# Summing the experts on DVE, spreading the keys on ACT, and another order of items

## The chip, the cores and the metric

The kernel runs on one core of a Trainium2 chip. Times are microseconds on the device, from the start of the program to its end. The engines are called as the profile calls them: PE (TensorE, the matrix engine; its weight loads are PEld), DVE (VectorE), ACT (ScalarE), POOL (GpSimd) and SP, which issues the DMAs. Each takes its own instructions in order and waits for the others through semaphores.

## The reference

One block of a network on x of 16 sequences x 512 tokens x 128 features, float32: a linear-attention layer and a mixture of experts, each behind a layer normalization and with a residual.

```
x = x + attn(layernorm(x))      # k, q, v = short conv of x W + b; k, q normalized per head;
                                # 16 heads of 8; a weighted delta rule over chunks; o W_out + b
x = x + ffn(layernorm(x)):
    scores = softmax(x gate_w^T);  w = scores on the top 2 of 8 experts, else 0
    g, u = x experts_gate_up;  h = silu(g) * u
    out = sum over e of w[:, e] * (h_e down_e)              # 8 experts
    out = out + sigmoid(x shared_gate) * shared(x)          # a ninth, shared expert
```

In attention each chunk needs a triangular solve, `(I + tril(B K^T)) U = V - B W`, then the state update `W = W + K^T U` and outputs from two states (`W` and its weighted average).

## The kernel before

The work is cut into 16 steps (4 groups of 4 sequences, 4 segments of 128 tokens). A step's tile has 128 partitions, which are 4 sequences x 32 tokens, and NJ = 4 groups j of such tokens. Chunks of the solve are 16 tokens long.

A step is made of 167 items. Some are DVE's own (`ln1`, `conv`, `solve`), most involve several engines: PE multiplies into PSUM, ACT or DVE takes the result out, POOL prepares operands. The items, in the order of a step:

- `ln1`, `xn1`: layer normalization; `prep` 0 to 7: transposition `xT` (0), the four projections (1 to 4), the norms (5, L422) and their spreading to k and q (6, 7); `conv` 0 to 3 on DVE, behind which ACT squares k and q (L659); `mix` and `cross` 0 to 14: POOL builds the elementwise products of keys, L1083; `prep` 8 to 15: PE sums them over heads (the gram products, L433).
- `solve` 0 to 29: 15 columns of forward substitution, two DVE instructions each, L885 and L887, over all chunks at once. The first has 960 columns of work, the last 64. The first product that needs the solved values is `u0.0`.
- The recurrence over the four groups j: `keys` (transposed keys), `stage` (POOL copies keys and queries under masks, nine instructions, L1093 to L1095), `S`, `u0`, `w0`, `u1`, `w1`, `usum`, `rep`, `O`, `Z`.
- `osquare`, `osum`, `onorm`, `oT`, `xout`: output normalization, projection, residual into `x1`.
- `ln2`, `xn2`, `ffn` 0 to 44: transposition, logits, 15 pairs of gate and up product (DVE's `hid`, L994, multiplies them), `route`, then 12 down products: three per group j, for experts 0 to 3, 4 to 7 and the shared one. ACT takes each expert's 128 columns out of PSUM with its weight as scale, into `wsum` (L727, nine blocks of 128 columns for one j, two buffers by j).

The items of one step stand at the places of the table PLACES. A place divided by 167 gives the lag in turns, the remainder the position inside a turn, so that a turn of the loop works on up to four steps at once, and every engine walks through the same list of 167 items. The order is written out by hand. The first turns and the last three leave out items of steps that do not exist. The four turns of a trip of the loop are unrolled.

The two places around which the change lies:

- `combine` (POOL, L1114 to L1121): once ACT has scaled the last part of a group j, five additions fold the nine blocks: 4 + 4 blocks, 2 + 2, 1 + 1, the shared block and `x1`, and the two sums into `x1`. ACT may overwrite a `wsum` buffer when `combine` of two groups earlier is done (`y_ready`); the store of `x1` by SP waits for the last one.
- `keys`: PE transposes the keys of one j (L440), ACT copies them from PSUM to `KT` (L673), POOL spreads them into four blocks, each multiplied by a mask that keeps the 32 rows of one sequence (`KTb`, L1101). PE's `w` and `Z` products read `KTb`. PE's `u` products overwrite the PSUM that `KT` was read from, and wait for ACT's copy (`kt_sb`).

Of the kernel before, what the change touches and what calls it, by code (L numbers as in the profile page):

```python
# [8 lines left out]
ALU = mybir.AluOpType  # L9
# [37 lines left out]
def done(n):  # L47

    return n + (1 + PRIMED)
# [39 lines left out]
def per(items, who):  # L89
# [6 lines left out]
        solve=(141, 147, 155, 157, 158, 161, 167, 170, 173, 176, 177, 182, 186, 187, 188, 192, 195, 198, 199, 201,  # L96
        203, 207, 208, 210, 215, 219, 220, 222, 224, 226),
        usum=(236, 243, 287, 335),
        S=(225, 252, 286, 336),
        u1=(234, 254, 290, 338),  # L100
        ffn=(394, 398, 402, 408, 416, 417, 422, 423, 425, 426, 433, 437, 440, 442, 443, 448, 450, 451, 452, 455, 459,
        462, 464, 467, 468, 469, 473, 480, 483, 487, 493, 497, 499, 506, 512, 514, 517, 519, 524, 528, 531, 538, 539,
        545, 548),
        rep=(239, 261, 305, 341),
        stage=(175, 191, 248, 327),
        O=(245, 278, 318, 346),
        osquare=(348,),
        osum=(351,),
        onorm=(356,),
        w1=(238, 263, 296, 360),  # L110
        oT=(363,),
        xout=(367,),
        ln1=(35,),
        xn1=(39,),
        carry=(42,),
        keys=(212, 240, 260, 329),
        prep=(46, 49, 51, 61, 70, 86, 104, 107, 127, 131, 137, 142, 148, 150, 152, 154),
        ln2=(384,),
        xn2=(388,),
        Z=(247, 277, 307, 390),  # L120
        u0=(229, 244, 272, 331),
        conv=(63, 66, 75, 79),
        w0=(232, 251, 282, 333),
        inverse=(90,),
        mix=(95,),
        cross=(97, 98, 100, 101, 102, 112, 113, 122, 124, 126, 136, 143, 144, 145, 156),
        route=(466,),
# [47 lines left out]
def delta_rule_moe_block(nc, x, consts, split, weights, out):  # L175
    with ExitStack() as ctx:
# [69 lines left out]
        KT = sb("KT", P)  # L246
# [34 lines left out]
        wsum = sb("wsum", 2, E + 1, D)  # L281
        whole = hid.rearrange("p k t -> p (k t)")[:, 0:sum(SPLIT.values())]
# [9 lines left out]
        def count(name, engine):  # L292
# [8 lines left out]
        var2_ready, x2n_ready, ffn_dve, logits_off, mix_ready = (  # L301
            count(n, "dve") for n in ("var2_ready", "x2n_ready", "ffn_dve", "logits_off", "mix_ready"))
# [6 lines left out]
        xb_ready, gram_done, q_staged, k_spread, u_summed, y_ready = (  # L309
            count(n, "pool") for n in ("xb_ready", "gram_done", "q_staged", "k_spread", "u_summed", "y_ready"))  # L310
# [5 lines left out]
        d_prep, d_solve, d_rec, d_ffn, p_prep, p_ffn = (  # L316
            sem(n) for n in ("d_prep", "d_solve", "d_rec", "d_ffn", "p_prep", "p_ffn"))
# [70 lines left out]
        def _(pe):  # L388
# [92 lines left out]
            def state(n, s, j, h):  # L481
                pe.wait_ge(u_sb, done(n.at(2 * NJ, 2 * j + h)))
                pe.wait_ge(k_spread, done(n.at(NJ, j)))
# [123 lines left out]
        def _(act):  # L607
# [93 lines left out]
            def ffn(n, q):  # L701
# [17 lines left out]
                elif name == "down":  # L719
# [5 lines left out]
                    act.wait_ge(y_ready, done(n.at(NJ, j - 2)))  # L725
# [45 lines left out]
        def _(dve):  # L771
# [4 lines left out]
            dve.memset(silu[:, 1, :], 0.0)  # L776
            dve.memset(score[:, :, :], -1.0)
# [203 lines left out]
            def ffn(n, q):  # L981
                name, k, who = FFN[q]
                bank = ps_f[q % FFN_BANKS]
                if who != "dve":
                    return
                dve.wait_ge(ffn_ps, done(n.at(len(FFN), q)))
# [59 lines left out]
        def _(pool):  # L1046
# [4 lines left out]
            ffn_chain = Chain(pool, p_ffn, 4 * NJ)  # L1051
# [60 lines left out]
            def combine(n, u, j):  # L1112

                pool.wait_ge(ffn_act, done(n.at(per(FFN, "act"), 1 + FB + 3 * j + 2)))  # L1114
                w = wsum[:, j % 2]
                ffn_chain.start(n, 4 * j)
                ffn_chain.link(pool.tensor_tensor(w[:, 0:4, :], w[:, 0:4, :], w[:, 4:8, :], ALU.add))  # L1117
                ffn_chain.link(pool.tensor_tensor(w[:, 0:2, :], w[:, 0:2, :], w[:, 2:4, :], ALU.add))
                ffn_chain.step(pool.tensor_tensor(w[:, 0, :], w[:, 0, :], w[:, 1, :], ALU.add))
                ffn_chain.link(pool.tensor_tensor(w[:, E, :], w[:, E, :], x1[:, u, j, :], ALU.add))  # L1120
                pool.tensor_tensor(x1[:, u, j, :], w[:, 0, :], w[:, E, :], ALU.add).then_inc(y_ready, 1)  # L1121

            def body(n, s, items):
                for lag, item in items:
# [11 lines left out]
                    elif kind == "keys":  # L1136
                        spread(m, j)
# [84 lines left out]
```

## Time and profile before

| | us |
|---|---|
| median of three runs | 1581.49 (1578.87 to 1582.38) |
| profiled execution | 1582.61 |
| its span, first to last instruction | 1580.5 |

The page gives busy time as a union over an engine's instructions, so overlapping matmuls count once. A matmul's duration in the trace includes its way through the array; in a row of products the distance between two of them is shorter than the duration, and the chain of waits shows that distance. The granted clock is given as a share of full speed: 1.00 is 2.4 GHz, 0.50 is 1.2 GHz. The order of magnitude to keep in mind is a turn of about 90 us, repeated thirteen times with all four steps present.

### The profile page before, as it was taken

The numbers are of one execution on the slowest core, as the hardware profiler recorded it, in microseconds if no ns is written. First come the engines' busy times: TensorE is split into PE (matmuls) and PEld (weight loads), VectorE is DVE, ScalarE is ACT, GpSimd is POOL, SyncE is SP. The second block draws the span as 40 slices with busy tenths as digits, with TensorE's granted clock in tenths as the row PEclk, the third lists the DMA queues.
The fourth block names the chain that finished last, engine by engine and source line by source line (L and its number), as shares of the span: only waits on it lengthen the run. The fifth ranks groups of instructions, "written<-read, shape, count | busy, mean of one in ns | idle before, by whom it ended". The sixth has DMA issues, their size and how long they took to land.

```text
span 1580.5 us, 44148 instructions
## 1 busy us (share of the span) xinstructions
PE 1351.2 (85%) x16560; PEld 1026.4 (65%) x16560; DVE 1201.0 (76%) x2201; ACT 716.4 (45%) x1637; POOL 903.2 (57%) x1396
## 2 busy tenths in 40 slices
PE   2447698998979898998989899898989989898987
PEld 1134467676766767766676778567676767667776
DVE  4574879798797979779797978869797887977532
ACT  3122244555454554545445454535445454544354
POOL 0507457564656767455675746457575646567333
PEclk9997698999989999999989999899989999898989
DMA  3000000000000000000000000000000000000000
GB/s 144 0 8 1 1 2 9 7 2 15 2 15 2 15 2 2 15 4 15 2 15 2 2 16 2 15 4 15 2 6 11 2 15 2 8 2 8 2 8 7
DMA packets 5408, 16.26 MB, mean 10 GB/s; under 512 B 576, under 2 KB 576, under 8 KB 4800
## 3 DMA queue, kind: packets, MB, share of 16 engines
q1 hardware_dynamic: 5184, 13.28, 2.3%
q8 instruction: 139, 2.28, 0.6%
q14 instruction: 85, 0.70, 0.1%
HBM read 9.09 MB, written 4.19 MB: 8 GB/s over the span
## 4 chain that ended last, share of the span: by engine, by line
PE 63%; DVE 19%; issue 11%; ACT 4%; POOL 2%; DMA 1%; DVEq 0%; ACTq 0%; SPq 0%; POOLq 0%
PE ps_f L394 8%; PE ps_prep L433 8%; PE ps_f L395 7%; PE ps_f L396 7%; DVE X L887 6%; PE ps_b L450 4%; PE ps_b L492 4%; DVE tmp L885 3%; PE ps_f L564 3%; DVE cv L850 3%; PE ps_f L565 3%; PE ps_a L467 2%; PE ps_w L477 2%; PE ps_a L462 2%; PE ps_prep L394 2%
## 5 line engine op out<-in xcount | busy, mean ns | idle before, releaser
L994 DVE TENSOR_TENSOR hid<-silu,ps_f 128x512 f32<-128x512 f32 x240 | 163.7, 682 | 135.8 <-PE ps_f L396 106.2
L394 PE MATMUL ps_f<-x2T_high,w_low 128*128 128x512 f32 (+1 forms) x496 | 254.1, 512 | 3.6 <-issue 1.8
L1108 POOL TENSOR_TENSOR UF<-Uh 128x128 f32<-128x128 f32 x64 | 45.9, 718 | 333.9 <-ACT Uh L680 333.9
L885 DVE TENSOR_TENSOR tmp<-G,X 128x960 f32<-128x960 f32 (+14 forms) x240 | 216.6, 903 | 24.6 <-POOL G L1083 13.2
L887 DVE TENSOR_TENSOR X<-X,tmp 128x960 f32<-128x960 f32 (+14 forms) x240 | 219.5, 915 | 3.1
L727 ACT ACTIVATE wsum<-ps_f,mixw 128x128 f32<-128x128 f32 x576 | 163.9, 370 | 107.2 <-PE ps_f L565 86.4
L733 ACT ACTIVATE silu<-ps_f 128x512 f32<-128x512 f32 x240 | 142.8, 595 | 143.3 <-PE ps_f L396 99.9
L564 PE MATMUL ps_f<-w_all,hid 128*128 128x128 f32 x1024 | 202.4, 279 | 0.9 <-DVE hid L994 0.9
L565 PE MATMUL ps_f<-w_all,hid 128*128 128x128 f32 x1024 | 198.9, 276 | 0.0
L395 PE MATMUL ps_f<-x2T_low,w_high 128*128 128x512 f32 (+1 forms) x496 | 197.9, 399 | 0.0
L396 PE MATMUL ps_f<-x2T_high,w_high 128*128 128x512 f32 (+1 forms) x496 | 197.7, 399 | 0.0
L1101 POOL TENSOR_TENSOR KTb<-KT,c_all 128x512 f32<-128x512 f32 x64 | 66.8, 1044 | 180.9 <-ACT KT L673 180.9
L564 PEld LDWEIGHTS ps_f<-w_all,hid 128*128 128x128 f32 x1024 | 156.4, 193 | 5.2 <-issue 3.3
L565 PEld LDWEIGHTS ps_f<-w_all,hid 128*128 128x128 f32 x1024 | 156.5, 193 | 0.0
L433 PE MATMUL ps_prep<-G,c_all 128*128 128x480 f32 x256 | 141.5, 636 | 16.2 <-POOL G L1083 8.4
L1083 POOL TENSOR_TENSOR G<-X,K 128x480 f32<-128x480 f32 (+14 forms) x240 | 153.2, 675 | 1.5
L647 ACT COPY G<-ps_prep 128x480 f32<-128x480 f32 x128 | 71.7, 560 | 154.3 <-PE ps_prep L433 152.8
L1094 POOL TENSOR_TENSOR QX<-Q,c_all 128x128 f32<-128x128 f32 x256 | 141.4, 552 | 0.0
L1093 POOL TENSOR_TENSOR KX<-K,c_all 128x128 f32<-128x128 f32 x256 | 135.0, 527 | 0.0
L394 PEld LDWEIGHTS ps_f<-x2T_high,w_low 128*128 128x128 f32 (+1 forms) x496 | 92.4, 186 | 54.2 <-issue 34.3
L1117 POOL TENSOR_TENSOR wsum<-wsum 128x512 f32<-128x512 f32 x64 | 96.9, 1514 | 49.3 <-ACT wsum L727 49.2
L901 DVE TENSOR_TENSOR Wm<-ps_w,c_all 128x512 f32<-128x512 f32 x128 | 87.7, 685 | 47.7 <-PE ps_w L477 45.8
(130 smaller groups left out, 2726.7 us busy)
## 6 DMA issues: line engine op xcount, KB each, us to landing
xin<-in_x SPq DMA_DIRECT2D x16, 256.0 KB, 2.7
out_y<-x SPq DMA_DIRECT2D x16, 256.0 KB, 2.1
hid<-in_split SPq DMA_DIRECT2D x1, 1925.0 KB, 12.8
w_all<-in_weights SPq DMA_DIRECT2D x1, 1352.5 KB, 8.6
c_all<-in_consts SPq DMA_DIRECT2D x1, 1243.0 KB, 5.6
hid<-in_split SPq DMA_DIRECT2D x1, 256.0 KB, 5.8
```

The costliest lines, as they stand in the source:

```text
L394: pe.matmul(o, lhs[1], rhs[0], start=True, stop=False)
L395: pe.matmul(o, lhs[0], rhs[1], start=False, stop=False)
L396: return pe.matmul(o, lhs[0], rhs[0], start=False, stop=True)
L433: mm = pe.matmul(ps_prep[:, 0:GCOLS], blockones, G[:, r * GCOLS:(r + 1) * GCOLS], start=True, stop=True)
L564: pe.matmul(o, hid[:, e, cols], wdown[:, e, :], start=e % 4 == 0, stop=False, skip_group_check=True)
L565: mm = pe.matmul(o, hid[:, E + e // 2, cols], wdown[:, E + e, :], start=False, stop=e % 4 == 3, skip_group_check=True)
L727: ins = act.activation(wsum[:, j % 2, e, :], bank[:, (e % 4) * D:(e % 4 + 1) * D], ACT.Copy, scale=mixw[:, j, e:e + 1])
L733: act.activation(silu[:, k % 2, :], bank[:, :], ACT.Silu).then_inc(ffn_act, 1)
L885: solve_chain.step(dve.tensor_tensor(tmp[:, :, :, 0:m], over(Ts, 1, 2), over(Xu[:, :, :, s], 3, m), ALU.mult))
L887: ins = dve.tensor_tensor(Xu[:, :, :, s + 1:], Xu[:, :, :, s + 1:], tmp[:, :, :, 0:m], ALU.add)
L994: dve.tensor_tensor(hid[:, k, :], silu[:, k % 2, :], bank[:, :], ALU.mult).then_inc(ffn_dve, 1)
L1083: pool.tensor_tensor(G[:, OFF[s]:OFF[s] + NCH * m].rearrange("p (c t) -> p c t", c=NCH), Bc[:, :, s + 1:], over(Kc[:, :, s], 2, m), ALU.mu ...
```

## The change

Three edits come together.

1. The nine blocks of a group are summed by one `tensor_reduce` on DVE, over the nine blocks at a stride of 128 words, into a new tile `ysum`; POOL adds `ysum` to `x1`. DVE waits for ACT's last scaling of the group and for POOL's addition of the group before (one `ysum`); POOL waits for DVE; ACT's wait for a free `wsum` buffer is now for the reduction (`y_summed`).
2. `KTb` is zeroed once at the start. ACT copies the transposed keys straight into it, four copies of 32 partitions each, into the block of their sequence. The mask product on POOL and its semaphore go. ACT waits for `Z` of two groups earlier, as POOL did; PE's `w` products wait for `kt_sb`.
3. PLACES is new: 167 items at other places. In positions of a turn, before and after: `solve` 0 at 141 and 113, `solve` 29 at 59 and 23 of the next turn; norms (`prep` 5) at 86 and 58; `xn1` at 39 and 8, `prep` 0 at 46 and 20, `prep` 1 to 3 at 49, 51, 61 and 26, 31, 35; `ln2`, `xn2` at 50, 54 and 27, 29; `u0.0` at 62 and 25; `conv` at 63 to 79 and 43 to 50; down products of one step from position 5 to 47 and from 151 to 24 of the next turn; `stage` 1 at 24 and 36; `xout` at 33 and 1.

```diff
             def keys(n, j):
                 act.wait_ge(k_ps, done(n.at(NJ, j)))
-                act.wait_ge(k_spread, done(n.at(NJ, j - 1)))
-                act.copy(KT[:, :], ps_a[:, 0:P]).then_inc(kt_sb, 1)
+                act.wait_ge(z_ps, done(n.at(NJ, j - 2)))
+                for b in range(GB):
+                    r = slice(CT * b, CT * (b + 1))
+                    ins = act.copy(KTb[r, j % 2, b, :], ps_a[r, 0:P])
+                ins.then_inc(kt_sb, 1)
...
-                    act.wait_ge(y_ready, done(n.at(NJ, j - 2)))
+                    act.wait_ge(y_summed, done(n.at(NJ, j - 2)))
...
+            dve.memset(KTb[:, :, :, :], 0.0)
...
+                elif name == "down" and k % 3 == 2:
+                    j = k // 3
+                    dve.wait_ge(ffn_act, done(n.at(per(FFN, "act"), turn(FFN, q))))
+                    dve.wait_ge(y_ready, done(n.at(NJ, j - 1)))
+                    dve.tensor_reduce(ysum[:, :], wsum[:, j % 2].rearrange("p e d -> p d e"), AX.X, ALU.add).then_inc(y_summed, 1)
...
-            def spread(n, j):
-                pool.wait_ge(z_ps, done(n.at(NJ, j - 2)))
-                pool.wait_ge(kt_sb, done(n.at(NJ, j)))
-                pool.tensor_tensor(KTb[:, j % 2], over(KT[:, :], 1, GB), over(batchmask, 2, P), ALU.mult).then_inc(k_spread, 1)
...
             def combine(n, u, j):
-                pool.wait_ge(ffn_act, done(n.at(per(FFN, "act"), 1 + FB + 3 * j + 2)))
-                w = wsum[:, j % 2]
-                ffn_chain.start(n, 4 * j)
-                ffn_chain.link(pool.tensor_tensor(w[:, 0:4, :], w[:, 0:4, :], w[:, 4:8, :], ALU.add))
-                ffn_chain.link(pool.tensor_tensor(w[:, 0:2, :], w[:, 0:2, :], w[:, 2:4, :], ALU.add))
-                ffn_chain.step(pool.tensor_tensor(w[:, 0, :], w[:, 0, :], w[:, 1, :], ALU.add))
-                ffn_chain.link(pool.tensor_tensor(w[:, E, :], w[:, E, :], x1[:, u, j, :], ALU.add))
-                pool.tensor_tensor(x1[:, u, j, :], w[:, 0, :], w[:, E, :], ALU.add).then_inc(y_ready, 1)
+                pool.wait_ge(y_summed, done(n.at(NJ, j)))
+                pool.tensor_tensor(x1[:, u, j, :], x1[:, u, j, :], ysum[:, :], ALU.add).then_inc(y_ready, 1)
```

## Rows read from the trace of the kernel before

**Rows 1.** Busy times of the page: engine, busy us (share of the span), instructions.
```profile
PE 1351.2 (85%) x16560; PEld 1026.4 (65%) x16560; DVE 1201.0 (76%) x2201; ACT 716.4 (45%) x1637; POOL 903.2 (57%) x1396
```

**Rows 2.** Chain of waits in one turn: start us, us, what.
```profile
835.31 0.65 PE ps_prep L422 x16
```

**Rows 3.** Windows of one turn: length, busy us of each engine, granted clock, DMA.
```profile
835.31:864.65 29.34, 29.34 (x355) 21.00 (x356) 19.81 (x44) 14.39 (x27) 22.85 (x41) 1.00 0.01 2
864.65:911.73 47.08, 41.47 (x446) 33.63 (x444) 42.88 (x74) 21.71 (x60) 31.59 (x43) 0.93 0.02 8
911.73:925.18 13.45, 11.25 (x244) 8.25 (x243) 12.49 (x22) 8.09 (x17) 2.35 (x3) 1.00 0.06 21
```

**Rows 4.** Waits of PE in that turn: total us, times, longest.
```profile
PE ps_prep L394 <- DVE xT_low L834: 2.9, 1, 2.9
```

**Rows 5.** Window behind PE's idle time, with the granted clock.
```profile
813.50:822.40 8.90, 8.05 (x55) 6.10 (x55) 7.79 (x24) 2.32 (x5) 4.96 (x8) 0.52 0.18 59
```

**Rows 6.** Timeline in the solve stretch: start us, us, engine and instruction.
```profile
885.47 1.79 POOL L1117 TENSOR_TENSOR wsum<-wsum 128x512 f32<-128x512 f32 x1
886.17 1.71 DVE L887 TENSOR_TENSOR X<-X,tmp 128x576 f32<-128x576 f32 x1
```

**Rows 7.** Groups of solve instructions, whole (page) and by form: busy us, mean ns.
```profile
L885 DVE TENSOR_TENSOR tmp<-G,X 128x960 f32<-128x960 f32 (+14 forms) x240 | 216.6, 903 | 24.6 <-POOL G L1083 13.2
L887 DVE TENSOR_TENSOR X<-X,tmp 128x960 f32<-128x960 f32 (+14 forms) x240 | 219.5, 915 | 3.1
L887 DVE TENSOR_TENSOR X<-X,tmp 128x960 f32<-128x960 f32 x16 | 18.7, 1166 | 0.5
L887 DVE TENSOR_TENSOR X<-X,tmp 128x832 f32<-128x832 f32 x16 | 26.0, 1624 | 0.1
L887 DVE TENSOR_TENSOR X<-X,tmp 128x64 f32<-128x64 f32 x16 | 4.2, 264 | 0.0
```

**Rows 8.** Groups of GpSimd's and ACT's operations that go, and of a staging.
```profile
L1117 POOL TENSOR_TENSOR wsum<-wsum 128x512 f32<-128x512 f32 x64 | 96.9, 1514 | 49.3 <-ACT wsum L727 49.2
L1118 POOL TENSOR_TENSOR wsum<-wsum 128x256 f32<-128x256 f32 x64 | 57.8, 902 | 5.0
L1119 POOL TENSOR_TENSOR wsum<-wsum 128x128 f32<-128x128 f32 x64 | 39.3, 614 | 5.0
L1120 POOL TENSOR_TENSOR wsum<-wsum,x 128x128 f32<-128x128 f32 x64 | 34.3, 536 | 0.0
L1121 POOL TENSOR_TENSOR x<-wsum 128x128 f32<-128x128 f32 x64 | 33.1, 517 | 5.0
L1101 POOL TENSOR_TENSOR KTb<-KT,c_all 128x512 f32<-128x512 f32 x64 | 66.8, 1044 | 180.9 <-ACT KT L673 180.9
L673 ACT COPY KT<-ps_a 128x128 f32<-128x128 f32 x64 | 17.4, 272 | 10.4 <-PE ps_a L440 10.4
L1094 POOL TENSOR_TENSOR QX<-Q,c_all 128x128 f32<-128x128 f32 x256 | 141.4, 552 | 0.0
```

**Rows 9.** Groups of DVE's reductions, by form.
```profile
L924 DVE TENSOR_REDUCE osum<-UX 128x64 f32<-128x512 f32 x16 | 11.0, 685 | 13.6 <-ACT UX L690 13.6
L963 DVE TENSOR_REDUCE lsum<-lexp 128x4 f32<-128x32 f32 x16 | 2.9, 179 | 0.0
```

**Rows 10.** Waits of the whole run, PE for the key spread.
```profile
PE ps_w L477 <- POOL KTb L1101: 1.3, 2, 0.8
```

**Rows 11.** Chain of the same turn, lengths of PE's products.
```profile
850.74 0.23 PE ps_f L394
857.99 0.81 PE ps_prep L433 x2
```

**Rows 12.** Groups of DVE's operations that change legs, by form.
```profile
L994 DVE TENSOR_TENSOR hid<-silu,ps_f 128x512 f32<-128x512 f32 x240 | 163.7, 682 | 135.8 <-PE ps_f L396 106.2 <-ACT silu L733 28.0
L817 DVE TENSOR_SCALAR x2n<-x,mv,rstd 128x128 f32<-128x128 f32 x64 | 26.0, 466 | 0.6
```

**Rows 13.** Windows of the filling turns, the first.
```profile
0.00:90.00 90.00, 28.81 (x53) 9.95 (x53) 48.73 (x70) 21.23 (x29) 22.23 (x42) 1.00 0.15 63
```

More of the change, by code:

```diff
@@ L95 @@
 PLACES = dict(
[L96 to L119, printed above, removed]
@@ new lines @@
+        520, 525),
+        xout=(335,),
+        solve=(113, 117, 124, 131, 132, 134, 135, 136, 140, 147, 153, 154, 155, 158, 159, 160, 161, 164, 169, 171,
+        172, 174, 176, 179, 180, 181, 182, 185, 188, 190),
+        ln1=(3,),
+        xn1=(8,),
+        prep=(20, 26, 31, 35, 44, 58, 75, 81, 104, 110, 115, 118, 123, 126, 127, 129),
+        carry=(22,),
+        u0=(192, 209, 244, 286),
+        ln2=(361,),
+        w0=(195, 221, 255, 289),
+        xn2=(363,),
+        u1=(197, 227, 261, 305),
@@ new lines @@
+        S=(199, 220, 268, 306),
+        usum=(201, 206, 253, 304),
+        stage=(143, 203, 219, 300),
+        w1=(204, 235, 273, 313),
+        rep=(205, 234, 276, 311),
+        keys=(165, 207, 238, 269),
+        conv=(43, 45, 49, 50),
+        O=(213, 250, 288, 316),
+        Z=(218, 251, 278, 315),
+        mix=(56,),
+        cross=(59, 64, 70, 72, 74, 78, 79, 80, 87, 89, 95, 96, 103, 114, 130),
+        inverse=(63,),
+        route=(439,),
+        osquare=(317,),
+        osum=(319,),
@@ L128 @@
+        onorm=(323,),
+        oT=(333,),
 )
@@ L300, in delta_rule_moe_block @@
             count(n, "dve") for n in ("s_sb", "w_sb", "ux_sb", "z_sb", "o_summed", "o_normed", "x1_ready"))
[L301 to L302 removed]
+        var2_ready, x2n_ready, ffn_dve, logits_off, mix_ready, y_summed = (
+            count(n, "dve") for n in ("var2_ready", "x2n_ready", "ffn_dve", "logits_off", "mix_ready", "y_summed"))
         prep_act, squares, v_silu, inverse_spread, kt_sb, u_sb, o_sb, o_squared, o_root, oT_sb = (
@@ L307, in delta_rule_moe_block @@
             count(n, "act") for n in ("ffn_act", "exp_done", "std_ready", "std2_ready", "xT_high", "x2T_high"))
-        xb_ready, gram_done, q_staged, k_spread, u_summed, y_ready = (
-            count(n, "pool") for n in ("xb_ready", "gram_done", "q_staged", "k_spread", "u_summed", "y_ready"))
+        xb_ready, gram_done, q_staged, u_summed, y_ready = (
+            count(n, "pool") for n in ("xb_ready", "gram_done", "q_staged", "u_summed", "y_ready"))
         prep_ps, k_ps, u_ps, s_ps, w_ps, rep_ps, o_ps, z_ps, oT_ps, xo_ps, ffn_ps = (
@@ L314, in delta_rule_moe_block @@
                                      "oT_ps", "xo_ps", "ffn_ps"))
-        d_prep, d_solve, d_rec, d_ffn, p_prep, p_ffn = (
-            sem(n) for n in ("d_prep", "d_solve", "d_rec", "d_ffn", "p_prep", "p_ffn"))
+        d_prep, d_solve, d_rec, d_ffn, p_prep = (
+            sem(n) for n in ("d_prep", "d_solve", "d_rec", "d_ffn", "p_prep"))
         def prime(eng, who):
@@ L482, in state @@
                 pe.wait_ge(u_sb, done(n.at(2 * NJ, 2 * j + h)))
-                pe.wait_ge(k_spread, done(n.at(NJ, j)))
+                pe.wait_ge(kt_sb, done(n.at(NJ, j)))
                 if j == 0 and h == 0:
@@ L983, in ffn @@
                 bank = ps_f[q % FFN_BANKS]
-                if who != "dve":
-                    return
-                dve.wait_ge(ffn_ps, done(n.at(len(FFN), q)))
+                if who == "dve":
+                    dve.wait_ge(ffn_ps, done(n.at(len(FFN), q)))
                 if name == "x2T":
@@ L1135, in body @@
                         stage(m, u, sm, j)
-                    elif kind == "keys":
-                        spread(m, j)
                     elif kind == "usum":
```

13 lines of the change are left out of this document (3 added, 10 removed).

## The prediction

> **What bounds the kernel now.** I read the busy times first. No engine is full: PE is at 85% of the span, DVE at 76%, POOL at 57%, ACT at 45% [rows 1]. So the limit has to be found inside one turn of the loop over the sixteen steps. The chain of waits gives the first corner: in each turn it passes through ACT's squares into PE at the norms (L422), and then stays on PE for a long stretch [rows 2]. The other two corners are the first and the last solve instruction. The windows give each engine's work in the three legs [rows 3]:
>
> - Leg A, from the norms to the first solve instruction: 29.3 us, PE busy in all of it, DVE in 19.8. PE sets the pace.
> - Leg B, from the first to the last of the 30 solve instructions: 47.1 us, DVE busy in 42.9. DVE sets the pace, and PE stands still for `xn` and then 2.9 us for `xT_low` [rows 4]. Behind that idle time PE's granted clock is 0.52 for 8.9 us, which is the lower of its two levels [rows 5]; most of this is hidden, because DVE is still solving.
> - Leg C, from the last solve to the next norms: 13.5 us, DVE busy in 12.5 (the convolution).
>
> The turn is 89.9 us. GpSimd matters only through DVE. In leg B a solve instruction of 576 columns takes 1.71 us while GpSimd's 512-column addition, itself stretched to 1.79 us, runs beside it [rows 6]. Alone it would be near 0.78 us: on the line through the 64-column form (264 ns) and the 960-column form (1166 ns) a column costs 1.007 ns [rows 7]. A turn has two instructions of each size 64m, m = 1 to 15: 7680 columns, of which 960 are paid with the 64-column form. On the line that is 2 x (15 x 0.264 + 6720 x 0.001007) = 21.5 us. Measured are (216.6 + 219.5) / 16 = 27.3 us [rows 7]. So 5.8 us of a turn is solve time lost to GpSimd; with the short copies and normalizations that stretch in the same way I take 7.3 us.
>
> The Trainium skill (SBUF — State Buffer, section Who interferes with whom) states this as a rule: a DVE instruction with two SBUF inputs and a GpSimd instruction that reads SBUF exclude each other for a whole instruction, and a `tensor_reduce` never takes part. The pair of 1.71 and 1.79 us agrees with the first half; that a reduction stays out of it no row here shows.
>
> **The expert sum.** It removes five GpSimd additions per group of tokens, 1.51 + 0.90 + 0.61 + 0.54 + 0.52 = 4.08 us, four times a turn = 16.3 us, and leaves one addition of about 0.52 us [rows 8]. GpSimd is not what ends a leg, so this is worth only what it does to DVE. It adds four reductions of 1152 columns to DVE. From 512 columns in 685 ns and 32 in 179 ns a column costs 1.054 ns, so one is 0.685 + 640 x 0.001054 = 1.36 us [rows 9]. Below that bound nothing speaks; above, the worst rate of a solve form (832 columns in 1.62 us, 1.95 ns each) [rows 7] would make it 2.2 us, because the inner stride is 128 words. I take 1.36, the same operation's rate: 5.4 us a turn on DVE, of which three fall into leg B and one into leg C; 2.2 us each would add 3.4 a turn. Each reduction waits for ACT's last scaling of its group and for GpSimd's addition of the group before; solve instructions and `xn` are queued behind it. In this leg DVE is behind PE, which waits for it twice, so PE's products and ACT's scalings are done when DVE comes to the sum, and I cost these waits at nothing; uncovered, a wait costs one ACT scaling of 128 columns, whose nearest row is the copy of 128 columns, 0.27 us [rows 8]. ACT in turn now waits for the reduction of two groups earlier instead of GpSimd's addition, and that is done earlier.
>
> The Trainium skill speaks against this part (VectorE: DVE Perf Modes, section Rules for kernel authors): it says to expect the lowest rate from `tensor_reduce` on a hot path and to consider restructuring. The reductions' 1.054 ns a column agree, they are no faster than the solve's 1.007. Read alone, without what GpSimd gives back below, the rule would make each turn 4.6 us and the run some 60 us longer than my sum.
>
> **The keys.** GpSimd loses the spread, 1.04 us four times a turn [rows 8]; PE waited for it 1.3 us in the whole run [rows 10], so nothing comes back there. ACT makes four copies of 32 rows instead of one of 128: 4 x 0.27 - 0.27 = 0.8 us more each, 3.2 us a turn, on an engine that is 45% busy. What waits behind it is PE's `u` product, which needs the last copy. For keys 2 and 3 several products lie between; for keys 1 only the logits product of about 0.6 us. Cost between 0 and 0.7 us a turn; I take 0, since ACT's copies begin right behind the transposition. A gain is bounded by the 1.3 us. The one new memset of the blocks lies at the start, beside the first loads.
>
> **The order.** The new order moves five things across my corners. Positions are those of the two lists.
>
> Leg A. Between the norms and the first solve PE no longer has one up product and one gram product, and has one key transposition more. From the chain a product is 3 x 0.23 = 0.70 us and a gram 0.81 us [rows 11]; the transposition I estimate at 0.1 us. 29.3 - 0.70 - 0.81 + 0.1 = 27.9 us.
>
> Leg B. Out of it go the second normalization, its statistics and its `x2n` (four instructions of 0.47 us that overlap [rows 12]; estimate 1.5 us for each half), and the scores' copy `ST` (0.7, the length of a `hid`); into it come one `hid` (0.68) [rows 12] and three reductions (4.1). Net +1.1 us. Against it stands what GpSimd gives back: it is busy 31.6 us in this leg [rows 3]; of that go the additions (16.3), two key spreads (2.1) and one `stage` that moves behind the last solve (nine instructions of about 0.5, 4.7 [rows 8]), and some 1.9 come in. A third is left. So of the 7.3 us lost I let 4.6 come back (ends: 0 and 7.3). 47.1 + 1.1 - 4.6 = 43.6 us.
>
> Leg C. Here the new order puts, between the last solve and the convolution, the fourth reduction (1.4), the second normalization (3.0) and `ST` (0.7), all on DVE: 13.5 + 5.0 = 18.5 us. It also puts three of the four projections, the scores and the transposition of `x2n` there on PE. In the new leg B PE has less to do than DVE, stands still ahead of the last solve for longer than the 2.9 us of now, and enters leg C at the lower clock. Now that stretch is 8.9 us at 0.52 and hidden; in leg C PE and DVE hand over to each other, and it is not. Full price 8.9 x 0.48 = 4.3 us, none if PE is not slowed. I take half: 20.6 us.
>
> **Sum.** 27.9 + 43.6 + 20.6 = 92.1 us against 89.9: +2.2 us a turn, for thirteen turns in which every stage is present, +28 us. The filling turns gain: twelve solve instructions move from the second turn into the first, where DVE is idle for 41 of 90 us [rows 13]; at 0.9 us they could give 10.9, I take 5. The last sum is 4.08 us of GpSimd now and 1.36 + 0.52 then, some 2 us. Net +21 us. The profiled execution is 1582.6 us (span 1580.5, 2.1 around it), 1.1 over the median: forecast 1603 us.
>
> **Rivals.**
>
> 1. *The exclusion of GpSimd pays more than the reductions cost* (faster). Nearly every removed addition gives DVE its time back, and a reduction, with one operand to read, is not held up: 6.5 of the 7.3 us come back, and PE, fed by its down products ahead of `xT_low`, keeps its clock. Legs 27.9 + 41.7 + 18.5 = 88.1, -1.8 a turn: 1582.6 - 23 - 7 = 1552 us. For it: DVE's own total is neutral (5.4 added, 4.6 to 7.3 given back), and the new list puts five down products between `xn` and its transposition. Against it: PE still waits at the last solve. It decides from about 5.5 us given back, if the clock holds too. Chance 0.36. This is also what the Trainium skill's rule on the shared read interface (SBUF — State Buffer, above) would have, as far as it goes.
> 2. *The lower clock costs its full price and returns ahead of the norms* (slower still). Legs 27.9 + 43.6 + 22.8, and 1 us lost in the next leg A: 95.3, +5.4 a turn: 1646 us. The late key copy would add to it. Chance 0.12.
> 3. *The terms cancel* (no change). With 5.5 us back and a quarter of the clock's price the turn is 90.4, and the fill pays the rest: 1582 us. Chance 0.09.
>
> My forecast's case has 0.43, with its own range of 1586 to 1632 us.
>
> **How the numbers follow.** A measurement of this kernel can tell about 0.2% from no change, 3 us. Faster: rival 1, 0.36. Same: rival 3, 0.09. Slower: the forecast and rival 2, 0.55. With nothing given back and the clock's full price the turn would be 27.9 + 48.2 + 22.8 = 98.9 us and the time 1693; with all 7.3 us back and no price 87.3 us and 1542. Both ends need every unknown on one side, so the range is cut to 1548 and 1642 us, which takes in rivals 1 and 3 and ends just short of rival 2.
>
> **What would show it.** In the profile after: the reduction at 1.3 to 1.4 us, 64 times, and ACT's copies of keys 256 times at about 0.27 us; solve forms of 576 and 832 columns down from 1.5 to 1.6 us toward 0.8 to 1.1; PE waiting for the last solve ahead of the first `u` of a step, a wait that does not exist now; a stretch at a granted clock near 0.5 right behind it. If that wait is missing, or PE's clock stays up through leg C, the forecast is wrong in its third leg and rival 1 has come in. If the solve forms stay long, the loss to GpSimd was not the additions'. If the turn is equal and the total not, fill and drain decided.

## The result, and the profile after

The changed kernel takes 1596.8 us (1595.0 to 1600.1, four runs) against 1580.2 us of the kernel before on the same chip (1578.7 to 1582.4). The ratio is 1.0106, 95% interval 1.0082 to 1.0131. The forecast was 1603 us and slower, with 1548 to 1642 as its range. The profiled execution after took 1595.0 us, 1.9 of it around the span.

The busy times of the page after, to set beside [rows 1]: GpSimd has lost 312.6 us, ACT has gained 53.6, and DVE has kept its total although it has taken over the sums.

```profile
span 1593.2 us, 44028 instructions
PE 1351.6 (85%) x16560; PEld 1023.7 (64%) x16560; DVE 1197.4 (75%) x2266; ACT 770.0 (48%) x1829; POOL 590.6 (37%) x1076
```

The groups of the page after: line, engine, operation, form and count, then busy us and mean ns of one, then the idle time before them and what ended it. The two solve lines (L889, L891) answer to the first two of [rows 7], L1000 is the new reduction, L1117 what is left on GpSimd, L675 the copies of the keys.

```profile
L889 DVE TENSOR_TENSOR tmp<-G,X 128x960 f32<-128x960 f32 (+14 forms) x240 | 180.2, 751 | 20.7 <-POOL G L1091 13.2 <-DVE X L891 0.5
L891 DVE TENSOR_TENSOR X<-X,tmp 128x960 f32<-128x960 f32 (+14 forms) x240 | 168.3, 701 | 4.6 <-issue 0.8
L1000 DVE TENSOR_REDUCE ysum<-wsum 128x128 f32<-128x1152 f32 x64 | 136.5, 2132 | 16.6 <-ACT wsum L730 16.6
L675 ACT COPY KTb<-ps_a 32x128 f32<-32x128 f32 x256 | 65.1, 254 | 35.2 <-PE ps_a L440 32.9
L1117 POOL TENSOR_TENSOR x<-x,ysum 128x128 f32<-128x128 f32 x64 | 36.0, 562 | 380.7 <-DVE ysum L1000 380.7
```

The solves take (180.2 + 168.3) / 16 = 21.8 us a turn against 27.3, practically the 21.5 of the undisturbed line. The reduction takes 2.13 us, not 1.36.

The windows of one turn cut as in [rows 3]: length, busy us of PE, PEld, DVE, ACT and POOL, granted clock, DMA. The legs are norms to first solve, first to last solve, last solve to next norms.

```profile
750.18:779.21 29.03, 29.03 (x351) 21.11 (x351) 19.08 (x43) 15.46 (x33) 20.23 (x37) 0.94 0.01 2
779.21:820.69 41.48, 36.59 (x429) 29.72 (x427) 37.95 (x64) 20.89 (x60) 11.50 (x19) 1.00 0.01 2
820.69:842.14 21.45, 16.44 (x239) 11.90 (x239) 16.96 (x38) 11.19 (x23) 4.99 (x12) 0.84 0.08 27
```

Leg B has lost 5.6 us and GpSimd's work in it 20; leg C has grown by 8.0, and its granted clock has gone from 1.00 to 0.84. What happens at its head is in the timeline of PE and of DVE (start us, us, instruction, in brackets the idle time before it):

```profile
820.93 0.46 PE L462 MATMUL ps_a<-c_all,X 128*128 128x128 f32 x2 [3.54 <-DVE X L891]
824.99 0.80 PE L462 MATMUL ps_a<-c_all,X 128*128 128x128 f32 x2 [2.51 <-DVE Wm L905]
829.76 0.47 PE L394 MATMUL ps_prep<-xT_high,w_low 128*128 128x512 f32 x1
```

```profile
820.60 2.19 DVE L1000 TENSOR_REDUCE ysum<-wsum 128x128 f32<-128x1152 f32 x1
822.72 0.86 DVE L809 BATCH_NORM_STATS2 stat<-x 128x6 f32<-128x128 f32 x4
824.24 0.69 DVE L905 TENSOR_TENSOR Wm<-ps_w,c_all 128x512 f32<-128x512 f32 x1
```

PE stands still 3.5 us for the last solve, works for 1.5 us, stands still again for `Wm`, which is queued on DVE behind the fourth reduction and the statistics, and then runs at half speed: the same two products take 0.80 us instead of 0.46, while the granted clock is 0.50. Only at 829.76 is a projection back at 0.47 us. Windows of that stretch, with the granted clock third from the end:

```profile
822.50:825.00 2.50, 0.01 (x1) 0.01 (x1) 2.31 (x12) 0.61 (x2) 0.45 (x1) 0.50 0.26 97
825.00:827.00 2.00, 2.00 (x12) 1.30 (x13) 1.13 (x5) 0.37 (x1) 0.00 (x0) 0.50 0.44 141
827.00:829.70 2.70, 2.70 (x14) 2.52 (x13) 0.10 (x1) 0.69 (x1) 2.60 (x7) 0.57 0.00 0
```

In the waits of the whole run (engine and tile waited for; us in total, times, longest) the first stood at 2.0 us before and the third at 15.0. The first line below is the wait of before, the other three are those of after:

```profile
PE ps_a L462 <- DVE X L887: 2.0, 1, 2.0
PE ps_a L462 <- DVE X L891: 53.3, 16, 3.9
PE ps_prep L422 <- ACT sq L659: 35.4, 16, 7.0
PE ps_a L462 <- DVE Wm L905: 23.0, 17, 2.5
```

**Where the 12.7 us of the span are.** I took the start of the norms and of the first and the end of the last solve in all sixteen turns from the timelines. From the third norms to the last one, 13 turns, the kernel before takes 1180.5 us and the one after 1201.7: +21.2 us, or 1.6 a turn. The first two turns lose 6.7 us (169.8 to 163.1), and what follows the last norms 1.9 (199.5 to 197.5). The typical turn of before is 89.9 to 90.7 us as forecast, but two of the thirteen take 94.1 and 94.2 us: where the loop jumps back the chain has 3.8 us in which PE waits for nothing that the profile shows ("issue"). The mean over turns 4 to 13 is 91.0 before (legs 29.3, 47.9, 13.8) and 92.6 after (28.6, 42.2, 21.8). All turns and legs given for the experiments are such means of the profiled execution.

### The profile page after: what moved, and what is told of

Read it like the earlier page. It is cut to its first block, busy times and chain, and to the rows that moved or that the text cites. A ratio compares the mean times of both kernels' runs of the same rounds, so it can differ in the third digit from the quotient of the medians.

```text
span 1593.2 us, 44028 instructions
## 1 busy us (share of the span) xinstructions
PE 1351.6 (85%) x16560; PEld 1023.7 (64%) x16560; DVE 1197.4 (75%) x2266; ACT 770.0 (48%) x1829; POOL 590.6 (37%) x1076
## 4 chain that ended last, share of the span: by engine, by line
PE 62%; DVE 16%; issue 14%; ACT 5%; POOL 2%; DVEq 1%; ACTq 0%; POOLq 0%
PE ps_f L394 8%; PE ps_prep L433 7%; PE ps_f L395 7%; PE ps_f L396 7%; DVE X L891 4%; PE ps_b L492 4%; PE ps_b L450 4%; DVE tmp L889 3%; PE ps_a L467 3%; PE ps_a L462 3%; PE ps_w L477 3%; PE ps_f L564 2%; PE ps_f L565 2%; DVE cv L854 2%; PE ps_prep L428 2%
## 5 line engine op out<-in xcount | busy, mean ns | idle before, releaser
L394 PE MATMUL ps_f<-x2T_high,w_low 128*128 128x512 f32 (+1 forms) x496 | 249.0, 502 | 2.5 <-issue 1.5
L1110 POOL TENSOR_TENSOR UF<-Uh 128x128 f32<-128x128 f32 x64 | 30.5, 477 | 479.5 <-ACT Uh L683 479.5
L889 DVE TENSOR_TENSOR tmp<-G,X 128x960 f32<-128x960 f32 (+14 forms) x240 | 180.2, 751 | 20.7 <-POOL G L1091 13.2
L1117 POOL TENSOR_TENSOR x<-x,ysum 128x128 f32<-128x128 f32 x64 | 36.0, 562 | 380.7 <-DVE ysum L1000 380.7
L891 DVE TENSOR_TENSOR X<-X,tmp 128x960 f32<-128x960 f32 (+14 forms) x240 | 168.3, 701 | 4.6 <-issue 0.8
L564 PEld LDWEIGHTS ps_f<-w_all,hid 128*128 128x128 f32 x1024 | 156.2, 193 | 13.5 <-issue 8.6
L1000 DVE TENSOR_REDUCE ysum<-wsum 128x128 f32<-128x1152 f32 x64 | 136.5, 2132 | 16.6 <-ACT wsum L730 16.6
L462 PE MATMUL ps_a<-c_all,X 128*128 128x128 f32 x256 | 64.6, 339 | 84.7 <-DVE X L891 53.3
L1101 POOL TENSOR_TENSOR KX<-K,c_all 128x128 f32<-128x128 f32 x256 | 129.4, 505 | 0.0
L1102 POOL TENSOR_TENSOR QX<-Q,c_all 128x128 f32<-128x128 f32 x256 | 128.1, 500 | 0.0
L462 PEld LDWEIGHTS ps_a<-c_all,X 128*128 128x128 f32 x256 | 49.1, 217 | 118.4 <-issue 63.5
```

The source lines that it names most:

```text
L394: pe.matmul(o, lhs[1], rhs[0], start=True, stop=False)
L462: mm = pe.matmul(ps_a[:, 0:P], X[:, v, 0, j, :], minus_ident, start=True, stop=fresh, skip_group_check=True)
L564: pe.matmul(o, hid[:, e, cols], wdown[:, e, :], start=e % 4 == 0, stop=False, skip_group_check=True)
L889: solve_chain.step(dve.tensor_tensor(tmp[:, :, :, 0:m], over(Ts, 1, 2), over(Xu[:, :, :, s], 3, m), ALU.mult))
L891: ins = dve.tensor_tensor(Xu[:, :, :, s + 1:], Xu[:, :, :, s + 1:], tmp[:, :, :, 0:m], ALU.add)
```

## The experiments

Twelve kernels ran, each beside the kernel before on the same chip.

### One part at a time

`sum_alone`: the kernel before, only the expert sum changed. The diff of the change's `combine` belongs to it. `ysum` shares a tile with ACT's squares here, so they have one more wait (`y_ready`); in the trace no wait of the squares ends with it, all end with DVE's convolution.

```diff
+        ysum = sq[:, 1, 3 * P:4 * P]
...
+                act.wait_ge(y_ready, done(n.at(NJ, -2 * NJ - 1)))
...
+                    dve.tensor_reduce(ysum[:, :], wsum[:, j % 2].rearrange("p e d -> p d e"), AX.X, ALU.add).then_inc(y_summed, 1)
```

> The kernel before with the expert sum alone moved to the DVE reduction; the keys' spread and the order stay as before (ysum lies in a part of sq that is free then). My theory: the reductions measured 2.13 us each in the kernel after, and in this order all four lie between the first and the last solve, where DVE sets the pace: +8.5 us a turn, against 5 to 7 us of solve and copy time that GpSimd no longer takes. So +1.5 to +3.5 us a turn, 1600 to 1630 us, and the solve total falls from 27.3 toward 23 us a turn. Rival, the solves are long for a reason other than the additions: their time stays near 27 us and the run is about 1581 + 14 x 8.5 = 1700 us. Second rival, the sum is a gain and only the order loses: below 1577 us.

`keys_alone`: the kernel before, only the keys changed (the diff of the change's `keys` and `spread`).

> The kernel before with the keys' edit alone: ACT writes the four blocks, GpSimd has no spread. My theory: ACT's three extra copies are hidden and GpSimd loses 1.04 us four times a turn, two of them beside solves: 1568 to 1582 us. Rival, the last of the four copies comes late for the next product on PE: 0.7 us a turn, 1585 to 1595 us.

`edits_old_order`: the kernel after with the PLACES of the kernel before.

> The kernel after with the old order of items: both edits, no reordering. My theory: the sum of the two single edits, 1590 to 1620 us, with the last solve still ahead of its reader (no PE wait for X of over 5 us in the whole run). Against the kernel after (1597) it tells what the order is worth: if the order loses time in the third leg, as the forecast had it, this kernel is faster than 1590; if the order is what makes room for the reductions, it is slower than 1600.

`order_keys`: the kernel after with the sum back on GpSimd (the diff of `combine` undone).

> The kernel after with the expert sum back on GpSimd: new order and new keys, old sum. My theory: the turn loses 4 x 2.13 = 8.5 us of reductions and gets back 5 to 7 us of solve time lost to GpSimd's additions, the second normalization no longer stands behind a reduction: 1.5 to 3.5 us a turn less than the kernel after, 1550 to 1580 us. Rival, the order was made for the reduction: GpSimd's chain of five additions (4.1 us) delays usum and stage behind it, PE waits for them, and the time is at or above the 1597 us of the kernel after.

| kernel | sum on | keys by | order | us | ratio to before, 95% | turn (legs) |
|---|---|---|---|---|---|---|
| before | GpSimd | GpSimd | old | 1580.2 | | 91.0 (29.3, 47.9, 13.8) |
| sum_alone | DVE | GpSimd | old | 1634.0 | 1.0318 to 1.0358 | 94.8 (29.5, 51.8, 13.6) |
| keys_alone | GpSimd | ACT | old | 1588.8 | 1.0046 to 1.0073 | 91.6 (29.8, 48.7, 13.2) |
| edits_old_order | DVE | ACT | old | 1629.3 | 1.0290 to 1.0321 | 94.9 (29.8, 51.8, 13.3) |
| order_keys | GpSimd | ACT | new | 1603.7 | 1.0129 to 1.0160 | 93.5 (28.6, 43.0, 21.9) |
| after | DVE | ACT | new | 1596.8 | 1.0082 to 1.0131 | 92.6 (28.6, 42.2, 21.8) |

The order alone was not tried: with the old keys GpSimd's `usum` of group 1 stands ahead of its spread for group 1 and waits for a product that needs that spread.

What follows. In the old order the sum costs 54 us, 4 above the range that I expected, and 40 beside the keys on ACT (`edits_old_order` against `keys_alone`). In the new order, against `order_keys`, it is a gain of 6 to 7, at the edge of what can be told (the intervals of the two ratios touch). The order costs 15 us with GpSimd's sum and gives back 32 with DVE's. `edits_old_order` took 9 us more than the range that I expected for it; by its own sign (slower than 1600) the order is what makes room for the reductions. The expectation for `order_keys` failed too, and its time is the rival's: the order pays only together with the reduction, and even then this kernel stays above the 1580.2 us of before. No one part of this change has a price of its own.

The reason that the rival gave for `order_keys` is not in its trace. PE waits for GpSimd's `usum` (`UF`) 6.3 us in the whole run, as in the kernel after. What is longer is the solves, (217.6 + 213.0) / 16 = 26.9 us a turn against 21.8, and with them PE's wait for the last one, 67.0 us against 53.3:

```profile
L888 DVE TENSOR_TENSOR tmp<-G,X 128x960 f32<-128x960 f32 (+14 forms) x240 | 217.6, 907 | 20.4 <-POOL G L1086 13.2
L890 DVE TENSOR_TENSOR X<-X,tmp 128x960 f32<-128x960 f32 (+14 forms) x240 | 213.0, 888 | 5.2
PE ps_a L461 <- DVE X L890: 67.0, 16, 4.7
```

Why the sum is so much cheaper in the new order was not tested by itself. Three things differ in the traces with the keys on ACT: three reductions lie between the solves instead of four (2.1 us a turn), the reductions wait 16.6 us for ACT in the whole run instead of 39.5, and the solves give back 5.1 us a turn instead of 3.8.

The reason in the old order is plain in leg B, where all four reductions lie and DVE sets the pace: 4 x 2.14 = 8.6 us come in, and the solves give back 27.3 - (191.7 + 183.3) / 16 = 3.9, and the three short copies of the leg some 1.6 (together 2.15 us in before, here 0.17 to 0.20 each); the leg grows by 3.4 in its typical turn (47.1 to 50.4). These are the solve and reduction groups of `sum_alone`, columns as above:

```profile
L887 DVE TENSOR_TENSOR tmp<-G,X 128x960 f32<-128x960 f32 (+14 forms) x240 | 191.7, 799 | 26.3 <-POOL G L1089 13.2 <-issue 6.3 <-DVE X L889 0.5
L889 DVE TENSOR_TENSOR X<-X,tmp 128x960 f32<-128x960 f32 (+14 forms) x240 | 183.3, 764 | 2.6
L998 DVE TENSOR_REDUCE sq<-wsum 128x128 f32<-128x1152 f32 x64 | 136.8, 2138 | 40.1 <-ACT wsum L729 40.1
```

The keys are no free move: the rival held, +9 us. In the waits of `keys_alone` PE waits for the last of ACT's four copies 33 times, up to 0.5 us:

```profile
PE ps_a L461 <- ACT KTb L674: 12.9, 33, 0.5
```

In the kernel after the same wait is 6.2 us in the whole run.

### The reduction's stride, and the clock

`sum_contig`: the kernel after, `wsum` stored so that the nine terms of a sum lie beside each other.

```diff
-        wsum = sb("wsum", 2, E + 1, D)
+        wsum = sb("wsum", 2, D, E + 1)
-                        ins = act.activation(wsum[:, j % 2, e, :], ...
+                        ins = act.activation(wsum[:, j % 2, :, e], ...
-                    dve.tensor_reduce(ysum[:, :], wsum[:, j % 2].rearrange("p e d -> p d e"), AX.X, ALU.add)
+                    dve.tensor_reduce(ysum[:, :], wsum[:, j % 2], AX.X, ALU.add)
```

> The kernel after with wsum stored column by column (128 x 9): ACT writes its scaled blocks with a stride of 9 words, the reduction reads its 1152 inputs in order. My theory: the 2.13 us of a reduction come from the inner stride of 128 words; in order it takes the 1.36 us of the forecast, DVE gets 0.77 us back four times a turn, all of it on the path (three between the solves, one ahead of Wm at the head of the third leg): -2.5 to -3.1 us a turn, 1557 to 1566 us. Rival, the stride is not what costs (a reduction of 9 at a time is simply slow): it stays at 2.1 us and the time at 1597. Second rival, the stride moves to ACT: its scalings get longer by more than 0.2 us each, the reductions wait for them and the time is not below 1590.

It took 1556.4 us, ratio 0.9811 to 0.9848: 40 us less than the kernel after, the term as expected. Its reduction, and ACT's scalings, which now write with the stride; the last line is the scalings of the kernel after:

```profile
L1000 DVE TENSOR_REDUCE ysum<-wsum 128x128 f32<-128x1152 f32 x64 | 86.2, 1347 | 22.0 <-ACT wsum L730 21.9
L730 ACT ACTIVATE wsum<-ps_f,mixw 128x128 f32<-128x128 f32 x576 | 177.8, 486 | 61.9 <-PE ps_f L565 60.8 <-PE ps_f L569 1.0
L730 ACT ACTIVATE wsum<-ps_f,mixw 128x128 f32<-128x128 f32 x576 | 162.7, 373 | 66.5 <-PE ps_f L565 65.0 <-PE ps_f L569 1.3
```

1.35 us: the forecast's 1.36 was the price of a reduction that reads in order. ACT's scaling, 373 ns in the kernel after, is 486 here; the reductions' wait for it grows only from 16.6 to 21.9 us in the whole run.

`contig_old_order`: the same layout in `sum_alone`.

> The kernel before with the sum's edit alone (1634 us in its strided form) and the column-by-column wsum; the keys and the order as before. My theory: leg B was 47.1 + 3.4 us with four reductions of 2.14 us; with 1.36 us each it gets 3.1 back: +0.3 us a turn and 6 us for the turns in which the loop jumps, 1580 to 1592 us, so the sum's edit is worth nothing in the old order even when it is cheap. Rival, the reductions' waits for ACT's scalings (40 us in the strided form) make the difference: 1605 to 1625 us. Second rival, it is a gain: below 1575 us.

1587.8 us, ratio 1.0026 to 1.0052, as expected: even at 1.35 us a reduction the sum is worth nothing in the old order (turn 91.9, legs 29.5, 48.7, 13.7).

`filler`: the kernel after, with products that nothing reads where PE waits for the last solve.

```diff
+                    pe.wait_ge(kt_sb, done(n.at(NJ, j)))
+                    if j == 0:
+                        for _ in range(10):
+                            pe.matmul(ps_a[:, P:2 * P], ident, minus_ident, start=True, stop=True)
                     pe.wait_ge(solved, done(n.at(1)))
-                    pe.wait_ge(kt_sb, done(n.at(NJ, j)))
```

> The kernel after with ten products of 128 columns more on PE (some 2.2 us at the higher clock; into columns of ps_a that nothing reads) while PE waits for the last solve, ahead of the first u of a step. My theory: the granted clock then stays at its higher level at the head of the third leg (now 0.50 to 0.57 for 7 us behind 3.5 us of standing still), and the third leg loses about 2 us: 26 to 35 us off, 1562 to 1575 us. Rival, that stretch is held by the hand-over between PE, ACT and DVE and not by PE's speed: clock up, time within 5 us of 1597. Second rival, ten products are not enough or come too early: the clock falls as before and the time is the same or up to 10 us longer.

1585.9 us (12 runs, 1577.1 to 1592.4; ratio 1.0014 to 1.0043): 11 us less than the kernel after, not 26 to 35. In the profiled execution the thirteen turns take only 2.9 us less, and the rest lies ahead of them and behind. `contig_filler` has both edits:

> Both of the two edits, the column-by-column wsum and the ten products. If each theory holds and they add up: 4.5 to 5 us a turn less than the kernel after, 1530 to 1545 us, below the kernel before. With the shorter reductions the last solve comes sooner, so PE's wait is 1.2 us rather than 3.5 and the ten products are up to 1 us too long; in that case the sum falls short and the time is 1545 to 1560. If the filler does nothing it equals the column-by-column kernel.

1529.8 us, ratio 0.9671 to 0.9696, as if both theories held and added up: 26.6 us less than `sum_contig`. But `filler` alone had missed its expectation, so they don't add up that simply: the ten products are worth 11 us beside the long reduction and 27 beside the short one. The timelines of PE at the head of leg C tell the two apart. The added products stand in line L461, where the profile counts two instructions for each. First `filler`, then `contig_filler`:

```profile
810.53 2.40 PE L461 MATMUL ps_a<-c_all 128*128 128x128 f32 x20
814.12 0.49 PE L465 MATMUL ps_a<-c_all,X 128*128 128x128 f32 x2 [1.20 <-DVE X L894]
818.36 0.80 PE L465 MATMUL ps_a<-c_all,X 128*128 128x128 f32 x2 [2.67 <-DVE Wm L908]
```

```profile
783.63 2.40 PE L461 MATMUL ps_a<-c_all 128*128 128x128 f32 x20
785.87 0.39 PE L465 MATMUL ps_a<-c_all,X 128*128 128x128 f32 x2
789.08 0.49 PE L465 MATMUL ps_a<-c_all,X 128*128 128x128 f32 x2 [1.74 <-DVE Wm L908]
```

In `filler` PE still stands 2.67 us for `Wm`, and its clock is at the lower level behind that (0.80 us for the two products); in `contig_filler` the second wait is 1.74 us and the clock stays up, as it does in leg C of eleven of the thirteen turns. To see whether it is the second wait, `filler_both` fills it too, with the long reduction kept:

```diff
+                if j == 0 and h == 1:
+                    for _ in range(8):
+                        pe.matmul(ps_a[:, P:2 * P], ident, minus_ident, start=True, stop=True)
                 pe.wait_ge(w_sb, done(n.at(2 * NJ, c - 1)))
```

> The kernel after (strided wsum) with idle PE time filled at both places of the turn's head: ten products before the wait for the last solve and eight more (1.9 us) before the second u, which waits 2.7 us for Wm. With the first ten alone the granted clock was still 0.50 behind the second wait, and 10 us came off; with the shorter reductions, where the second wait is 1.7 us, it stayed at 1.00. My theory: the clock falls for the second wait here, so filling that one too keeps it at 1.00 and the third leg gets 2 us shorter than with the first ten: 1555 to 1566 us. Rival, it was the shorter reduction and not the clock that moved the third leg in the combined kernel: 1580 to 1590 us, as with the first ten alone.

1568.7 us, ratio 0.9899 to 0.9933: 28 us less than the kernel after, 17 less than `filler`, 3 above the range that I gave. The two windows at the head of its leg C, to be set against the 0.50 to 0.57 of the kernel after:

```profile
806.92:811.00 4.08, 3.56 (x53) 2.92 (x53) 3.89 (x11) 1.35 (x3) 0.45 (x1) 1.00 0.12 44
811.00:815.00 4.00, 3.78 (x36) 2.92 (x39) 2.05 (x7) 1.64 (x3) 2.21 (x6) 1.00 0.32 92
```

The clock stays at 1.00 through leg C in eleven of the thirteen turns; in the mean a leg C has 0.5 us at the lower clock, where `filler` has 4.5 and the kernel after 7.9. Products that nothing reads, put only where PE stood still, take 28 us off the run. The lower clock of leg C is thereby shown to be on the path. Its price is 1.7 us a turn: in the profiled execution the thirteen turns take 22.4 us less than in the kernel after, and leg C goes from 21.8 to 20.1; the rest of the 28 lies ahead of the thirteen turns and behind.

### Who stands ahead of Wm

`contig_filler_move` puts the last down product with its reduction, and the second normalization's statistics, behind the first `w`; `contig_move` is the same without the ten products.

```diff
+for late in ((3, ("ffn", 44)), (2, ("ln2", 0))):
+    ORDER.remove(late)
+    ORDER.insert(ORDER.index((1, ("w", 0, 0))) + 1, late)
```

> The combined kernel (wsum column by column, ten products) with the last down product and its reduction, and the second normalization's statistics, moved in every engine's list behind the first w of a step. DVE then makes the first Wm at once instead of behind 1.35 + 1.4 us of reduction and statistics, and PE's second u waits for it no longer (1.7 us a turn now): 13 x 1 to 1.7 us off, 1508 to 1518 us. Rival, the normalized x2n, that much later, becomes what PE waits for, or the moved products fall on PE where it has no idle time: no change from 1530 or up to 10 us more.

> The same move without the ten products. My theory of the clock: PE still stands 2 to 3 us before the first u, but no longer before the second, and the low stretch at the head of the third leg gets shorter or goes: 1515 to 1535 us. If the clock falls all the same, 1540 to 1556 us, and the ten products are worth some 27 us here as they were before the move.

1565.0 us (0.9881 to 0.9932) and 1581.1 us (1.0001 to 1.0031), 35 and 25 us more than without the move, far outside both expectations: the theory that only `Wm` matters fell, and the rival's wait came at more than three times the price that it allowed. In `contig_move` the granted clock falls to 0.50 in every leg C, in eight of the thirteen turns twice. The wait for `Wm` is gone from PE's first rows in `contig_filler_move`, and a longer one has come, for the normalized tokens, 3.1 us a turn in the mean:

```profile
PE ps_f L549 <- DVE x2n L827: 49.5, 16, 4.0
```

`contig_filler_late` therefore moves the product and its reduction alone, to behind the normalization:

```diff
+ORDER.remove((3, ("ffn", 44)))
+ORDER.insert(ORDER.index((2, ("xn2", 0))) + 1, (3, ("ffn", 44)))
```

> The combined kernel (wsum column by column, ten products) with only the last down product and its reduction moved behind the second normalization; its statistics stay ahead of the first Wm. In the move that took the statistics along (1565 us) PE waited 3.4 us a turn for x2n. My theory: that wait came from the statistics and the reduction standing ahead of x2n; here x2n is as early as in the combined kernel, and the first Wm no longer stands behind the reduction: 0.8 to 1.4 us off a turn, 1512 to 1520 us. Rival, the reduction, which then waits for ACT's last scaling, holds up ST, UX and Wm that are queued behind it on DVE, and PE waits for one of them: 1530 to 1560 us.

1512.5 us, ratio 0.9557 to 0.9583, at the low end of what was expected: the best kernel here, 4.3% below the kernel before and 5.3% below the one after. Its turn is 87.4 us (28.1, 40.5, 18.7), and the clock is 1.00 in leg C of all thirteen turns. Of the 17 us that it takes less than `contig_filler`, 8.5 lie in the thirteen turns, the rest ahead of them and behind. The same place in its timelines, PE and then DVE:

```profile
780.69 0.94 PE L574 MATMUL ps_f<-w_all,hid 128*128 128x128 f32 x6
781.60 0.49 PE L467 MATMUL ps_a<-c_all,X 128*128 128x128 f32 x2
```

```profile
780.85 0.69 DVE L910 TENSOR_TENSOR Wm<-ps_w,c_all 128x512 f32<-128x512 f32 x1
781.66 1.12 DVE L826 TENSOR_SCALAR x2n<-x,mv,rstd 128x128 f32<-128x128 f32 x4
782.69 1.35 DVE L1005 TENSOR_REDUCE ysum<-wsum 128x128 f32<-128x1152 f32 x1
784.27 0.69 DVE L904 TENSOR_TENSOR ST<-ps_b,c_all 128x512 f32<-128x512 f32 x1 [0.23 <-PE ps_b L452]
```

The real down product now fills the wait for `Wm`, and the reduction runs where DVE stood idle ahead of `ST` (3.4 us in the kernel after).

## Why the prediction was right, and which terms were not

The direction and the places held: +1.6 us a turn where +2.2 was forecast, legs 28.6, 42.2 and 21.8 where 27.9, 43.6 and 20.6 stood, leg B shorter, leg C longer, with the new wait and the lower clock in it. But two terms were off by some 3 us a turn each, and they cancel. So the direction came out right by luck. `sum_contig` is this change with the reduction at the price that the forecast put into its sum, and it runs in 1556.4 us: faster than before, and close to the 1552 of rival 1, although the clock still falls in its leg C (20.7 us). At its own price for the reduction, then, the change is a gain; the kernel after is slower than before by the 0.77 us more that each reduction takes.

- **The reduction, 1.36 us: mis-sized.** It measured 2.13, near the upper bound of 2.2, and for the reason named there, the inner stride: read in order it takes 1.35. That the bound itself came so close is chance: its rate, 1.95 ns a column, is that of a solve instruction stretched by GpSimd (the same form takes 1.03 us in the kernel after), which says nothing of a reduction's stride. I chose between ends far apart by the operation (the reductions of [rows 9], which read in order) where the access pattern decided. That is 0.77 us four times a turn, 3.1 us; `sum_contig` gives 40 us for it. The Trainium skill (SBUF — State Buffer, section Door 1: The DMA port swizzle) says that consecutive accesses to one 16-byte line of the memory run at full bandwidth and that each access which crosses to a new line pays a penalty. The trace agrees in kind (0.79 us more for 1152 reads 512 bytes apart), and so does ACT, whose writes 36 bytes apart take 486 instead of 373 ns; how long a line is no run here shows.
- **What GpSimd gives back, 4.6 us: mis-sized the other way.** All of it came. In leg B of the turns shown the solves fall from 13.5 + 14.1 to 10.8 + 10.7 us (6.1), `xn` and the scaling of `o` by 0.5, and the copies of 36 and 4 columns that stay in the leg from 0.70 and 0.23 to 0.18 and 0.17 (0.6): 7.2 us, at the upper end of 7.3. Another 1.5 us fell in the second normalization, which has moved to leg C (its copy of 4 columns from 1.22 to 0.17, `x2n` from 1.55 to 1.11). This half of rival 1 came in. The reductions, for their part, are not drawn into it: all 64 lie between 2.08 and 2.19 us, and in `sum_alone` a GpSimd multiplication of 128 columns that lies wholly within one takes 0.42 us, its undisturbed length. That agrees with the second half of the rule that the prediction cited from the Trainium skill (SBUF — State Buffer, section Who interferes with whom), for which it had no row. `order_keys` shows whose the solves' part is: with the additions back on GpSimd they are at 26.9 us a turn. The short copies stay short there (0.17 to 0.30 us), so their part came with the order as well.
- **The keys, nothing (0 to 0.7 us): the upper end held**, in the old order 0.6 us a turn in the mean, 9 us in the run. In the new order the edit was not measured by itself; PE's wait for the last copy is 0.4 us a turn there.
- **Leg C, 18.5 us and half the clock's price: right in kind.** The new PE wait for the last solve came (3.3 us a turn), the granted clock is 0.50 to 0.57 behind it for 7 us, and the price, 4.3 x 1/2, measured 1.7. With it and 0.8 us more for the fourth reduction the leg would be 21.0; the other 0.8 of its 21.8 I can't place. What I had not seen is the second wait, for `Wm` behind the fourth reduction and the statistics. With the first wait filled it still brings the clock down (`filler` against `filler_both`). PE does not always enter the leg at the lower clock, as I had it: in seven of the thirteen turns the clock falls only in leg C, up to 1.9 us behind the last solve. The second wait has a price of its own: moving the last down product and its reduction out of the way of `Wm` brought another 17 us (`contig_filler_late`).
- **Leg A, 27.9 us: between two kinds of turn.** In eight of the thirteen turns the lower clock comes back at the norms, as rival 2 had it, and leg A takes 29.0 us at 0.94; in five it takes 27.5 at 1.00, with the same 351 products (one window of leg A of each kind, columns as above). What decides between the two was not tested.

```profile
842.14:871.09 28.95, 28.95 (x351) 21.07 (x351) 19.10 (x42) 15.41 (x33) 20.22 (x37) 0.94 0.01 2
934.71:962.20 27.49, 27.49 (x351) 20.13 (x351) 18.61 (x42) 15.48 (x33) 20.27 (x37) 1.00 0.01 2
```

- **Fill -5 and end -2 us: right in sum** (-6.7 and -1.9). The end is right by accident: the last sum took 2.18 + 0.45 us, and then the chain has 3.67 us of issue, which no step named:

```profile
1583.81 2.18 DVE ysum L1000
1586.06 0.45 POOL x L1117
1586.51 3.67 issue
```

- **Left over.** 2.2 a turn was worked out on the typical turn; before pays some 3.8 us extra in each of the two turns in which the loop jumps, after 3.0 and 0.4. That is about 4 of the 8 us by which the span grew less than forecast. Why the new order loses less there was not tested.

## What to carry to other kernels

Price a reduction by how its operand lies in memory, not by the operation alone; a layout in which the terms lie side by side moved this kernel from 1% slower to 1.7% faster, because each reduction lost 0.79 us and the 113 ns that each scaling gained fell on an engine with room. Moving work to the engine that sets the pace can pay where the engine it leaves disturbs that one, but what it pays depends on the order of the work around it: with the keys on ACT, the same sum cost 40 us in one order and gained some 7 in another. A forecast whose sum comes out right still has to be checked term by term: here the time was met, and the case that the terms describe was another one. Where a new wait of PE appears, look for the next one behind it as well, and for the granted clock behind both: filling one of two waits brought 11 us, filling both 28.

## What the hardware showed that I had not expected

What GpSimd takes from DVE falls on instructions of a few columns too, and can be many times their length: in leg B of before one copy of 4 columns took 1.22 us and the other 0.23, a copy of 36 columns 0.70; in the kernel after such copies take 0.17 and 0.18, and in `sum_alone`, where only the additions are gone, 0.17 to 0.20. The long one lies beside a GpSimd addition of 512 columns that began just ahead of it; both lines are of the kernel before:

```profile
905.70 1.26 POOL L1117 TENSOR_TENSOR wsum<-wsum 128x512 f32<-128x512 f32 x1
905.77 1.22 DVE L811 COPY rstd<-mv 128x4 f32<-128x4 f32 x1
```

Four copies of 32 partitions cost ACT 254 ns each, hardly less than one of 128 (272 ns, [rows 8]): dividing a copy by partitions multiplies its price. And ten products without use, on an engine that had been waiting, made the run shorter in all three pairs of kernels that differ by them alone (11, 27 and 16 us).
